# The closing sum over a token's eight result rows: one strided VectorE pass, or three in-place additions per piece

**Trace summary.** One profiled execution on the slowest core, in us unless ns is written; L12 is line 12 of the kernel. 1 busy time (PEld: TensorE's weight loads), 2 busy tenths in 40 slices (PEclk: granted clock), 3 DMA queues, 4 the chain that ended last, 5 costly groups with the idle time before them and its releaser, 6 DMA issues. The chain is left out here.

```text
span 412.8 us, 7897 instructions
## 1 busy us (share of the span) xinstructions
PE 283.6 (69%) x2110; PEld 195.8 (47%) x2110; DVE 259.3 (63%) x664; ACT 220.9 (53%) x485; POOL 194.7 (47%) x218
## 2 busy tenths in 40 slices
PE   3529689998889957889888330059999999960000
PEld 1325334654546534545554220049999999950000
DVE  4459966779687649787774240016656665633997
ACT  2457779895988947989877020004454555540000
POOL 6683711046226793157305756705666666670000
PEclk9999979999999989999999855559999999995555
DMA  7999999500009998024201349679998777437941
GB/s 209 388 400 379 249 217 217 176 2 2 0 2 303 340 344 274 10 76 153 79 2 70 123 163 298 205 233 322 329 398 295 240 225 230 148 105 306 425 159 38
DMA packets 54156, 83.95 MB, mean 203 GB/s; under 512 B 5730, under 2 KB 48075, under 8 KB 53104
## 3 DMA queue, kind: packets, MB, share of 16 engines
q1 hardware_dynamic: 46960, 64.44, 49.5%
q0 software_dynamic: 7168, 19.17, 12.5%
HBM read 42.41 MB, written 42.99 MB: 207 GB/s over the span
## 5 line engine op out<-in xcount | busy, mean ns | idle before, releaser
L951 DVE TENSOR_REDUCE nmax<-psS 128x2 f32<-128x512 f32 x128 | 83.6, 682 | 19.5 <-PE psS L549 19.4
L1363 POOL DMA_INDIRECT terms<-ye,xe x64 | 62.2, 972 | 40.0 <-issue 37.3
L757 ACT ACTIVATE probs<-psST 128x512 f32<-128x512 f32 x128 | 70.7, 599 | 11.2 <-PE psST L569 10.2
L1327 POOL DMA_INDIRECT slots<-rows,idx x48 | 47.4, 987 | 20.6 <-issue 16.1
L549 PE MATMUL psS<-kT,qT 128*128 128x512 bf16 x128 | 45.3, 396 | 13.3 <-DVE nmax L951 13.3
L678 PE MATMUL psST<-wgu,xeT 128*128 (+1 forms) x256 | 54.0, 334 | 0.0
L569 PE MATMUL psST<-qm,kT 128*128 128x256 bf16 x256 | 45.7, 281 | 1.4 <-ACT probs L757 1.1
L671 PE MATMUL psS<-identf,xe 128*128 128x128 f32 x128 | 25.8, 285 | 28.2 <-DMA xe<-slots 28.2
L1188 DVE COPY xeT<-psS 128x256 f32<-128x256 f32 x64 | 27.2, 424 | 28.6 <-PE psS L671 26.1
L861 ACT ACTIVATE sg<-psST 128x96 f32<-128x96 f32 x64 | 16.1, 251 | 53.8 <-PE psST L678 53.8
L867 ACT ACTIVATE ye<-psT,xe 128x256 f32<-128x256 f32 x64 | 30.4, 475 | 22.0 <-PE psT L690 21.6
(11 more groups left out here) (165 smaller groups left out, 495.2 us busy)
## 6 DMA issues: line engine op xcount, KB each, us to landing
slots<-zrow SPq DMA_DIRECT2D x1, 12288.0 KB, 37.6
xe<-slots SPq DMA_DIRECT2D x64, 192.0 KB, 3.6
wgu<-in_L_ffn_gate_up_proj SPq DMA_DIRECT2D x24, 384.0 KB, 6.1
terms<-zrow SPq DMA_DIRECT2D x8, 1024.0 KB
fin<-terms SPq DMA_DIRECT2D x8, 1024.0 KB, 11.8
wd<-in_L_ffn_down_proj SPq DMA_DIRECT2D x4, 1536.0 KB, 24.0
wgu<-in_L_ffn_gate_up_proj SPq DMA_DIRECT2D x2, 1536.0 KB, 13.6
terms<-ye,xe POOLq DMA_INDIRECT x64, 3.4
```

Of the source, the lines that this page charges most:

```text
L757: act.activation(probs[:, g % 2, j * 2 * N:(j + 1) * 2 * N], psST[j % 2][:], ACT.Exp, scale=SCALE).then_inc(exp_done, 1)
L951: dve.tensor_reduce(nmax[:, g % 2, t, 2 * ct:2 * ct + 2], psS[t][:].rearrange("p (h k) -> p h k", h=2), AX.X, ALU.max, negate=True).then_i ...
L1327: pool.indirect_dma_start(out=slots, out_offset=bass.IndirectOffsetOnAxis(ap=idx[:, t, k:k + 1], axis=0), in_=there[:, t, :], in_offset=No ...
L1363: pool.indirect_dma_start(out=terms, out_offset=bass.IndirectOffsetOnAxis(ap=xe[:, e % RING, ID + e:ID + e + 1].bitcast(U32), axis=0), in_ ...
```

**Timings so far.**

| what | us |
|---|---|
| median of 3 runs | 415.75 (414.6 to 416.56) |
| the profiled execution, its own time | 414.76 |
| span of that execution, first to last instruction | 412.8 |
| span covered by VectorE instructions | 259.3 (63%) |
| covered by the eight reduces of L1221 | 28.7 |
| covered by the eight gated additions of L1224 | 3.9 |

**Reference program.**

```python
y = jnp.sum(y_flat.reshape(-1, K, H) * topw.reshape(-1, K)[..., None], axis=1)   # K = 8, H = 256
...
x = x + jnp.tanh(g_ffn[0]) * y
```

**Change tried.** The reduce of a piece is replaced by three `tensor_tensor` additions in place on `fin`: the first adds the upper half of the piece's 2048 numbers to the lower half (1024 numbers per partition), the second does the same with 512, the third with 256. Their operands are contiguous. The gated addition then reads `fin[:, t, 0:256]` and not `total`, which is gone. Each addition raises `fin_links`, and each that reads an addition's output holds for it. The gated addition of piece t - 1 is issued between the second and the third addition of piece t, and the first addition of piece t + 1 comes right behind the third of piece t. SP's list and POOL's are as before.

```diff
--- before.py
+++ after.py
@@ -229,7 +229,6 @@
         hT = sb("hT", [P, 2, C], F32)
         assert top[0] <= nc.sbuf_usable_end
         fin = at("fin", [P, NT, TOPK * D], F32, gu_base)
-        total = at("total", [P, NT, D], F32, arena)
 
         ctxall = at("ctxall", [P, NT, CD], F32, late - 4 * NT * CD)
         rw = at("rw", [E, D], F32, late - 4 * NT * CD - 4 * D)
@@ -1216,13 +1215,35 @@
                 estep(s, s)
 
 
+            def fold(t, part):
+
+                width = TOPK * D >> (part + 1)
+                if part == 0:
+                    dve.wait_ge(fin_in[t], 16)
+                else:
+                    hold(dve, fin_links, fold_count[t, part - 1])
+                dve.tensor_tensor(fin[:, t, 0:width], fin[:, t, 0:width], fin[:, t, width:2 * width],
+                                  ALU.add).then_inc(fin_links, 1)
+
+            def put_out(t):
+
+                hold(dve, fin_links, fold_count[t, 2])
+                dve.scalar_tensor_tensor(xall[:, t, :], fin[:, t, 0:D], gates[:, 3:4], xall[:, t, :], ALU.mult,
+                                         ALU.add).then_inc(out_ready, 1)
+
+            order = [(0, 0)]
             for t in range(NT):
-                dve.wait_ge(fin_in[t], 16)
-                dve.tensor_reduce(total[:, t, :], fin[:, t, :].rearrange("p (k d) -> p d k", d=D), AX.X,
-                                  ALU.add).then_inc(fin_links, 1)
-                hold(dve, fin_links, t + 1)
-                dve.scalar_tensor_tensor(xall[:, t, :], total[:, t, :], gates[:, 3:4], xall[:, t, :], ALU.mult,
-                                         ALU.add).then_inc(out_ready, 1)
+                order += [(t, 1), (t, 2)] + ([(t + 1, 0)] if t + 1 < NT else [])
+            fold_count = {key: n + 1 for n, key in enumerate(order)}
+            fold(0, 0)
+            for t in range(NT):
+                fold(t, 1)
+                if t > 0:
+                    put_out(t - 1)
+                fold(t, 2)
+                if t + 1 < NT:
+                    fold(t + 1, 0)
+            put_out(NT - 1)
 
 
         @block.gpsimd
```

**Predicted.** The tail was taken as bound by DVE, mostly its reduce. DVE's 21.89 us from 377.91 ends at 399.80, span 401.9, profiled execution 403.8, plus 1.0 to the median: 404.8 us, range 403.0 to 407.5.

**Effect.** The kernel now needs 2.5% less time.

The changed kernel took 404.57 us (median of 4 runs, 404.01 to 404.91) where the kernel before, in the runs beside it, took 415.31: a ratio of 0.9746, 95% interval 0.9723 to 0.9769. That is 10.7 us less. The forecast was 404.8 us and a gain of 10.9.

A forecast was written before the change was run, and what follows sets the result against it.

The forecast's parts named there:

- The tail is bound by DVE, and DVE by the reduce: Tail from 377.9 us: DVE's 32.81 us set its length, nearly all reduce, 8 x 3.586 = 28.7 us.
- The reduce is dear for its hops: Tail reduce: strided pass takes 1.68 ns per number, 3585 ns; 2048 contiguous numbers would take 2329 ns.
- the line through the additions: Pace from SBUF additions of 256 (419 ns) and 512 numbers (692 ns): 1.066 ns per number plus 146 ns fixed.
- The other support, L951: The kernel's other reduce, reading 512 numbers side by side in 682 ns, cited for the contiguous pace.
- The durations: Tail, per piece: additions of 1024, 512 and 256 numbers take 1238, 692 and 419 ns, the gated addition 485.
- The gaps: Between DVE tail instructions: 0.10 us late behind an open hold, 0.085 early when the hold is already met.
- The sum: DVE's part of the tail: 2.464 + 6 x 2.679 + 3.349 = 21.89 us against 32.81, a gain of 10.9.
- The loads are next: Loads of `fin`, 2.5 us a piece, stay ahead by 1.05 us at the end; DVE saving beyond that wouldn't show.
- Rival 3: Tail holds already met still cost 0.10 late, not 0.085 early: 3.0 us more, 407.7; chance 9%.
- rival 4: Tail loads bind: 403.7, or 406.2 if stores mix in, pushing the last landing to 397.9; together 9%.
- Rival 1: Tail additions slow at 2.89 ns per number, as the slow L940: 26.2 us more, 431; chance 3%.
- Rival 2: Pace comes from the tile, not the stride: tail additions at 1.68 per number, 8.8 us more, 413.6; chance 3%.

The follow-up runs named there:

- r_contig: Kernel before, with each piece's reduce reading its 2048 numbers side by side (wrong sums for this layout): 404.29 us, ratio to before 0.9755.
- f_in_line: Changed kernel without interleaving: three additions and the gated addition of one piece, then the next piece; 406.91 us, ratio to before 0.9794.
- r_late_gate: Kernel before with only the order changed: reduce of piece t + 1 issued ahead of the gated addition of piece t; 413.69 us, ratio to before 0.9968.
- f_no_second: Changed kernel with the second addition of each piece left out (sums incomplete): 403.43 us, ratio to before 0.9712.
- r_step4: Kernel before, with the reduce reading its 2048 numbers in steps of 4 numbers (16 bytes), true sum left out: 415.86 us, one run.
- r_step64: Kernel before, with the reduce reading its 2048 numbers in steps of 64 numbers (256 bytes), true sum left out: 413.50 us, one run.
- f_strided_first: Changed kernel, with each piece's first addition walking the same 1024 numbers in the old reduce's order: 411.02 us, one run.
- f_pool_beside: Changed kernel with 20 POOL additions of 512 numbers on a scratch tile, from the first piece's landing: 423.15 us, one run.
- f_halves: Changed kernel with first and last pieces' loads in halves and their first additions in two parts of 512 numbers: 404.27 us, ratio to before 0.9731.

**Why the prediction came out right, point by point.**

- **The tail is bound by DVE, and DVE by the reduce.** Right: the gain of DVE's part, 11.0, is the gain of the kernel.
- **The reduce is dear for its hops.** It was predicted as 2329 ns for contiguous numbers, from the line through the additions; r_contig has 2278. The other support, L951, was weaker than it read: that reduce takes its numbers from PSUM, the memory that PE writes its results to, and not from SBUF. Two readings of the prediction were loose: the later reduces ran beside some DMA, not none (the earlier trace rows has a share of 0.32), and the highest and lowest run of before lay up to 1.15 us from their median, not within 1.
- **The durations.** 1238, 692, 419 and 485 were taken; 1221, 692, 421 and 479 came. The one extrapolated term, 1238, was 17 ns too high.
- **The gaps.** 0.10 behind an open hold, 0.085 of overlap behind a met one; f_in_line and r_late_gate have both. Rival 3, that a met hold costs as much as an open one, is out.
- **The sum.** 21.89 against 21.79, the piece 2.679 against 2.66. That the median came within 0.2 us of the forecast is partly luck. DVE's end was set at 399.80 and came at 400.38, since the first piece came 0.68 late, and the profiled execution took 404.36 where 403.8 was expected. Against that, I added 1.0 us from the profiled execution to the median, as it was before, and the difference was 0.2. The two errors nearly cancelled; both are of the size by which executions of one kernel differ here.
- **The loads are next.** The mechanism was right, f_no_second shows it; the margin was put at 1.05 us and is 0.5. At the second piece there was next to none, as the prediction's own 380.37 against 380.4 says: the second load lands at 374.0 + 7.0 = 381.0, and its addition starts at 381.07. That no DVE saving beyond 1.05 would show was wrong, as it left out the chain behind the last landing, which f_no_second shortened by 0.8. The last load takes 19.3 us to land and not 18.8. It took 18.7 to 19.1 in the kernels with 3.5 us or more a piece (before, r_late_gate, r_step4 to r_step64, f_strided_first, f_pool_beside) and 19.2 to 19.5 in those with less, f_halves, with its other loads, left aside. The latter issue more stores while the loads run (five before the last landing in the changed kernel, four before), and it is the last load alone that is late. So some stores may mix in, a small share of what rival 4 had priced at 2.5 us; that this is the cause was not shown.
- **Rival 1, slow additions.** Out for this kernel, and its price was put on the wrong scale: I gave it 2.89 ns a number, but f_pool_beside shows a wait of 1.0 us per instruction beside POOL, which short operations feel most. The slow L940, 1628 ns and not 692 beside POOL's additions, fits that in kind and size.
- **Rival 2, no faster pace than the reduce's.** Out: 1221 ns for 1024.

The expectation of mine that failed is that of f_halves, in the term of the second half's landing: 1.1 or 0.8 us of gain were expected if DVE or the loads set the end, and none came, the third outcome that I had named. Its reason there, other loads held up, was not tested. In f_no_second the waits for the loads were 0.5 to 1.1 us a piece and not 0.3 to 0.5, and the gain 1.1 us in the medians and not 1.3 to 1.6. r_late_gate saved 1.3 us in the medians (414.98 for before in its comparison), as expected; its DVE part, 378.43 to 408.80 + 0.87 = 409.67, is 31.24, 1.57 less than 32.81, since eight gaps close and not the seven that I had counted (8 x 0.185 = 1.48).

**What to carry to other kernels.**

Compare the ns per number of a costly VectorE pass with that of a contiguous one in the same trace: 1.68 against 1.07 was all that had to be seen here, and halving sums over whole rows were the way to get the order without moving data. In a chain of short dependent operations put one that is independent behind each producer: here that removed 0.10 us of wait and gained 0.085 of overlap every time. Then see at once what is next, here loads at 2.5 us against 2.66, and whether POOL works beside VectorE: each instruction of this tail with two streams from SBUF took 1.0 us more beside a POOL that added, and four short instructions pay that four times. Whether the old pair of a reduce and a gated addition would pay it twice or once was not measured.

**What the runs showed of the hardware that I had not expected.**

- The price of a hop is a step: none at 4 or 8 bytes (2278, 2277 ns), full at 16 bytes (3767 ns), where it is even a little dearer than at 64 bytes to 1 KB (3558 to 3585 ns).
- In f_halves, with the first 1 MB load split in two of 512 KB, the whole of it landed 1.6 us later (6.5 against 4.9 us after the first issue). That is one profiled execution, the slowest of six.
- Beside a POOL that adds without pause, DVE instructions of 1024, 512 and 256 numbers with two SBUF inputs all took 0.9 to 1.1 us more, and the two engines took turns, at 1.67 and 1.68 us an instruction.
